# Layer 2's outputs as three interleaved parts, and layer 3's tables, clearing and first loads beside its norms

## The diff under test

The outputs of layer 2 become three generators, the readout and the two halves, each running through all four batches. Three strings give, for each engine, the order in which the generators take their steps. The readout has PSUM banks 0 and 1, each half three banks; a half's two up products share one. `xs` and `xn_all` get a second buffer each. The `pick` table becomes one column for each expert, broadcast as the matmul's weights. In layer 3 the attention's buffers are allocated before the norms, and the norms' buffers lie inside them; tables and clearing are woven beside the norms, and the closing meeting becomes waits for named lines.

```diff
-    s.pick = sb([P, E2, P])
+    s.pick = sb([P, E2])
-        o.xs = sb([P, TB], BF16)
+        o.xs = [sb([P, TB], BF16) for _ in range(2)]
-    s.xn_all = sb([P, T])
+    s.xn_all = [sb([P, T]) for _ in range(2)]
-    run(outputs2_pe(k, s, keep))
-    run(outputs2_act(k, s, keep))
-    run(outputs2_dve(k, s, keep))
+    side_by_side3_pe(k, s)
+    side_by_side3_act(k, s)
+    side_by_side3_dve(k, s)
...
+def moe2_banks(half):
+    return 2 + 3 * half, 3 + 3 * half, 4 + 3 * half
...
+    def pick(x):
+        mm(bank(ps, bb), s.pick[:, x:x + 1].broadcast_to([P, P]), o.combT[:], start=True, stop=True)...
...
     for x in range(E2):
+        yield
         pe.wait_ge(v, "scaled", b, x)
         if x:
-            pe.wait_ge(a, "hid", b, x - 1)
+            pe.wait_ge(a, "hid", b, x - 1, 1)
-        for j in range(2):
-            mm(ps[0:F2S[j], b0 + 2 + j, :], s.up[:, x, j * P:j * P + F2S[j]], o.xs[:], ...)
+        mm(bank(ps, bc), s.up[:, x, 0:P], o.xs[x % 2][:], ...)
         if x + 1 < E2:
+            yield
+            pick(x + 1)
+        yield
+        pe.wait_ge(a, "hid", b, x, 0)
+        mm(ps[0:F2S[1], bc, :], s.up[:, x, P:F2], o.xs[x % 2][:], ...)
...
+TURNS3_PE = (
+    "rabrrrrrrrraabbarrabrababarbbaaabbbrbraaaabbbbaaababbbaaababbbaaababbbaaababbbaaabbababababarrbraababrabab"
...
+LETTERS3 = {"r": "readout", "a": "half0", "b": "half1"}
...
+def side_by_side3_pe(k, s):
+    in_turn(TURNS3_PE, {"readout": each_batch(lambda b: readout2_pe(k, s, b)), "half0": each_batch(lambda b: moe2_pe(k, s, 0, b)),
+                        "half1": each_batch(lambda b: moe2_pe(k, s, 1, b))}, LETTERS3)
...
 def tables3_pool(k, s):
-    nc.gpsimd.memset(s.rel_b[:], 0.0).then_inc(*g.mark())
-    for r in range(R):
-        nc.gpsimd.memset(s.bias[r][:], 0.0).then_inc(*g.mark())
-    for z in range(2):
-        nc.gpsimd.memset(s.q[z][:], 0.0).then_inc(*g.mark())
-        nc.gpsimd.memset(s.k[z][:], 0.0).then_inc(*g.mark("zero"))
+    nc.gpsimd.memset(s.rel_b[:], 0.0).then_inc(*g.mark("rel_b"))
+    for x in (s.q[0], s.k[0], s.k[1], *s.bias):
+        nc.gpsimd.memset(x[:], 0.0).then_inc(*g.mark("zero", 0))
+    for m in range(2 * B):
+        k.pool.wait_ge(k.queue(f"cut_stored{m % 2}"), m)
+    nc.gpsimd.memset(s.q[1][:], 0.0).then_inc(*g.mark("zero", 1))
...
+def prepare3_sp(k, s, keep):
+    sp, loads, tables = k.nc.sync, k.queue("c3_loads"), tables3_sp(k, s)
+    sp.dma_start(s.wq, ...); sp.dma_start(s.wk, ...)
+    next(tables)
+    sp.dma_start(keep.x_d, k.xT[:]).then_inc(*k.queue("x_stored").mark("all"))
     for m in range(2 * B):
         k.sp.wait_ge(k.line("cut3_dve"), "lo", 2 * m + 1)
         sp.dma_start(keep.cut_d[m // 2, m % 2].rearrange("c p t -> p c t"), s.cut[m % 2])...
+        if m in (4, 6):
+            next(tables, None)
+    run(stack_sp(k, s, keep, 0))
...
-    run(woven(norms3_act(k, s, keep), cuts3_act(k, s, keep)))
-    run(woven(norms3_dve(k, s, keep), cuts3_dve(k, s, keep)))
-    k.meet()
+    run(woven(norms3_act(k, s, keep), cuts3_act(k, s, keep), tables3_act(k, s)))
+    run(woven(norms3_dve(k, s, keep), cuts3_dve(k, s, keep), tables3_dve(k, s)))
+    tables3_pool(k, s)
+    for line in ("norm3_pe", "norm3_act", "norm3_dve", "cut3_pe", "cut3_act", "cut3_dve", "made3_act", "made3_dve"):
+        for engine in (k.pe, k.act, k.dve, k.pool, k.sp):
+            engine.wait_ge(k.line(line))
```

More of the change, by code:

```diff
@@ L1880, with in_turn @@
            "r": "rec", "b": "back", "c": "turns", "w": "experts", "q": "turn0", "x": "x"}
-def in_turn(turns, parts):
+def in_turn(turns, parts, letters=LETTERS):
     for letter in turns:
-        next(parts[LETTERS[letter]], None)
+        next(parts[letters[letter]], None)
     for part in parts.values():
@@ L2099, in outputs2_read_sp @@
             sp.dma_start(chunks(s.zx[:, 1, j]), of_batch(keep.xconv[:, j], b)).then_inc(*xc.mark(b))
-        if b:
[L2101 to L2110, removed]
-    for j in range(2):
[L2112 to L2123, removed]
@@ L2126, in readout2_act @@
[L2126 to L2142, removed]
-    act.wait_ge(e, "var", b)
-    k.loaded = None
-    nc.scalar.activation(s.stat[:, 0], ps[:, 4, 0:2], ACT.Sqrt, bias=k.eps5[:]).then_inc(*a.mark("root", b))
@@ L2148, in readout2_dve, with readout2_lines @@
-def readout2_dve(k, s, keep, b):
-    nc, dve, ps = k.nc, k.dve, k.ps
-    e, a, v = k.line("out2_pe"), k.line("out2_act"), k.line("out2_dve")
+        if b >= 2:
+            for h in range(2):
+                k.sp.wait_ge(k.line(f"moe2{h}_pe"), "shared", b - 2, 1)
+                k.sp.wait_ge(k.line(f"moe2{h}_dve"), "scaled", b - 2, E2 - 1)
+        sp.dma_start(chunks(s.xn_all[b % 2][:]), of_batch(keep.xn, b)).then_inc(*k.queue(f"xn_back{b % 2}").mark(b))
+def readout2_lines(k):
+    return k.line("out2_pe"), k.line("out2_act"), k.line("out2_dve")
@@ new lines, in readout2_pe @@
+def readout2_pe(k, s, b):
+    nc, pe, ps, (e, a, v) = k.nc, k.pe, k.ps, readout2_lines(k)
+    mm = nc.tensor.matmul
+    for n in range(4):
+        j, h = n // 2, n % 2
+        yield
+        if n >= 2:
+            pe.wait_ge(a, "y", b, n - 2)
+        elif b:
+            pe.wait_ge(v, "mean", b - 1)
+            pe.wait_ge(a, "root", b - 1)
+        mm(bank(ps, n % 2), s.read_w[:, j * P:(j + 1) * P], s.ret[:, b, h * TB:h * TB + TB], start=True, stop=True).then_inc(
+            *e.mark("y", b, n))
+    yield
+    pe.wait_ge(v, "sum", b)
+    mm(ps[:, 0, 0:2], s.group[:], s.stat[:, 0], start=True, stop=True).then_inc(*e.mark("mean", b))
+    yield
+    pe.wait_ge(v, "sum2", b)
+    mm(ps[:, 1, 0:2], s.group[:], s.stat[:, 1], start=True, stop=True).then_inc(*e.mark("var", b))
@@ new lines, in readout2_act @@
+def readout2_act(k, s, b):
+    nc, act, ps, (e, a, v) = k.nc, k.act, k.ps, readout2_lines(k)
+    for n in range(4):
+        j, h = n // 2, n % 2
+        yield
+        act.wait_ge(e, "y", b, n)
+        if b:
+            act.wait_ge(k.line("moe20_pe"), "out", b - 1)
+            act.wait_ge(k.line("moe21_pe"), "out", b - 1)
+        nc.scalar.activation(s.y[:, j, h * TB:h * TB + TB], bank(ps, n % 2), ACT.Copy, accum_out=s.sums[:, j, h:h + 1]).then_inc(
+            *a.mark("y", b, n))
+    for n in range(4):
+        j, h = n // 2, n % 2
+        yield
+        act.wait_ge(v, "mean", b)
+        act.wait_ge(a)
+        nc.scalar.activation(s.sq[:], s.y[:, j, h * TB:h * TB + TB], ACT.Square, bias=s.ab[:, 1, j:j + 1],
+                             accum_out=s.sums[:, j, h:h + 1]).then_inc(*a.mark("y2", b))
+    yield
+    act.wait_ge(e, "var", b)
+    k.table(ROOT)
+    nc.scalar.activation(s.stat[:, 0], ps[:, 1, 0:2], ACT.Sqrt, bias=k.eps5[:]).then_inc(*a.mark("root", b))
@@ L2151, in readout2_dve @@
+def readout2_dve(k, s, b):
+    nc, dve, ps, (e, a, v) = k.nc, k.dve, k.ps, readout2_lines(k)
     tt = nc.vector.tensor_tensor
-    dve.wait_ge(a, "y", b)
+    yield
+    dve.wait_ge(a, "y", b, 3)
     tt(s.stat[:, 0], s.sums[:, :, 0], s.sums[:, :, 1], ALU.add).then_inc(*v.mark("sum", b))
+    yield
     dve.wait_ge(e, "mean", b)
-    nc.vector.tensor_scalar(s.ab[:, 1], ps[:, 4, 0:2], -1.0, None, ALU.mult).then_inc(*v.mark("mean", b))
+    nc.vector.tensor_scalar(s.ab[:, 1], ps[:, 0, 0:2], -1.0, None, ALU.mult).then_inc(*v.mark("mean", b))
+    yield
@@ L2179, in moe2_lines @@
     return k.line(f"moe2{half}_pe"), k.line(f"moe2{half}_act"), k.line(f"moe2{half}_dve")
+def moe2_banks(half):
+    return 2 + 3 * half, 3 + 3 * half, 4 + 3 * half
 def moe2_pe(k, s, half, b):
-    nc, pe, ps, b0, o = k.nc, k.pe, k.ps, 4 * half, s.half[half]
+    nc, pe, ps, (ba, bb, bc), o = k.nc, k.pe, k.ps, moe2_banks(half), s.half[half]
     e, a, v = moe2_lines(k, half)
-    mm, xn, cols = nc.tensor.matmul, s.xn_all[:, half * TB:(half + 1) * TB], slice(half * TB, half * TB + TB)
+    mm, xn, cols = nc.tensor.matmul, s.xn_all[b % 2][:, half * TB:(half + 1) * TB], slice(half * TB, half * TB + TB)
+    def pick(x):
+        mm(bank(ps, bb), s.pick[:, x:x + 1].broadcast_to([P, P]), o.combT[:], start=True, stop=True).then_inc(
+            *e.mark("pick", b, x))
+    yield
@@ L2186, in moe2_pe @@
     pe.wait_ge(k.line("out2_dve"), "y", b)
     if b:
[L2188 to L2190 removed]
+        pe.wait_ge(a, "rounded", b - 1, E2 - 1)
     for j in range(2):
[L2192 to L2195 removed]
@@ L2196, in moe2_pe @@
-    yield from steps(3)
+        mm(bank(ps, ba), s.out_w[:, j], s.y[:, j, cols], start=(j == 0), stop=(j == 1)).then_inc(*e.mark("out", b))
+    yield
+    pe.wait_ge(k.queue(f"xn_back{b % 2}"), b)
+    if b:
+        pe.wait_ge(v, "scaled", b - 1, E2 - 1)
+    for t in range(NT):
+        mm(ps[:, bb, t * E2:(t + 1) * E2], xn[:, t * P:(t + 1) * P], s.wr[:], start=True, stop=True).then_inc(*e.mark("logits", b))
+    yield
+    if b:
+        pe.wait_ge(a, "hid", b - 1, E2 - 1, 1)
+    mm(bank(ps, bc), s.sup[:, 0:P], xn, start=True, stop=True).then_inc(*e.mark("shared", b, 0))
@@ L2197, in moe2_pe @@
+    yield
     pe.wait_ge(v, "comb", b)
     for t in range(NT):
```

(204 more changed lines are left out.)

40 lines of the change are left out of this document (27 added, 13 removed).

## The computation

```python
# layer 2, output half, for each batch
y  = retrieved @ readout_w
y  = (y - mean) * rsqrt(var + 1e-5) * gn_w + gn_b       # mean, var over time and group
y  = y * silu(z) + D_param * x_conv
s  = xn + y @ out_w
# mixture of 8 experts, 2 of them for each token, hidden size 176
score = sigmoid(xn @ gate_w.T);  choose top 2 of score + expert_bias
h  = bf16(relu((xn * score_e) @ w_up[e].T)) ** 2         # bf16 products
moe = sum over chosen e of bf16(h @ w_down[e].T) + relu(xn @ shared_up.T) ** 2 @ shared_down.T
x  = x + s * silu(moe)
# layer 3
xn = layernorm(x)
q, k, v = xn @ Wq.T, xn @ Wk.T, xn @ Wv.T                # 16 heads of 8
qk = (q @ k.T + skewed(q @ rel_embed.T)) / sqrt(8) - 1e9 * upper_triangle
s  = softmax(qk) @ v @ Wp.T + bp
x  = x + s * silu(ffn(xn))
```

## Baseline

| what | value |
|---|---|
| time, median of 3 runs | 3511.08 us (3501.28 to 3514.46) |
| the profiled execution's own time / its span | 3514.53 us / 3512.5 us |
| granted TensorE clock, mean | 0.839 |
| PE busy | 2471.9 us (70%) |
| DVE busy | 2562.8 us (73%) |
| ACT busy | 1625.3 us (46%) |
| POOL busy | 521.3 us (15%) |
| layer 2's outputs | about 1971 to 2310 us of the span |
| layer 3's norms, tables, first loads | about 2310 to 2434 us |

### One profiled run, no edit

How to read it: one execution, slowest core, us unless ns; L and a number is a source line. 1 busy time by engine, 2 the same in 40 slices (tenths; PEclk the granted TensorE clock), 3 DMA queues, 4 the chain that set the end, 5 groups by cost and what they waited for, 6 DMA issues and landing times.

```text
span 3512.5 us, 39858 instructions
## 1 busy us (share of the span) xinstructions
PE 2471.9 (70%) x13729; PEld 1342.2 (38%) x13729; DVE 2562.8 (73%) x5553; ACT 1625.3 (46%) x3180; POOL 521.3 (15%) x530
## 2 busy tenths in 40 slices
PE   3697968778687795867540377761787778778778
PEld 1343333333333343333210122221555555556554
DVE  3495989989999899998966466651566666666663
ACT  1336244362443534344132144461666666666662
POOL 0000303003030120302002000003222212121210
PEclk9798978879787797877755678785899999999999
DMA  2011001011011010101000311014776777677651
GB/s 67 2 29 42 27 31 27 24 35 32 27 27 30 27 37 19 30 25 29 23 18 13 107 30 30 7 73 106 208 218 200 209 219 213 202 215 200 206 150 50
DMA packets 312976, 286.92 MB, mean 82 GB/s; under 512 B 16476, under 2 KB 286446, under 8 KB 311206
## 3 DMA queue, kind: packets, MB, share of 16 engines
q1 hardware_dynamic: 312774, 284.38, 28.1%
HBM read 151.48 MB, written 124.45 MB: 79 GB/s over the span
## 4 chain that ended last, share of the span: by engine, by line
DVE 40%; PE 26%; ACT 14%; issue 14%; POOL 3%; DMA 2%; SPq 1%; DVEq 0%; POOLq 0%; ACTq 0%
DVE t L2542 4%; PE banks L2565 3%; PE banks L2609 3%; ACT t L2477 2%; DVE t L1017 2%; DVE t L1169 2%; DVE t L952 1%; PE banks L2526 1%; ACT L144 1%; DVE t L807 1%; DVE t L808 1%; ACT t L1395 1%; POOL t L2509 1%; DVE t L1700 1%; DVE t L1704 1%
## 5 line engine op out<-in xcount | busy, mean ns | idle before, releaser
L2542 DVE CUSTOM_DVE_ANT_0 t<-banks,t 128x896 f32<-128x896 f32 (+7 forms) x512 | 381.7, 753 | 159.4 <-PE banks L2528 75.7
L2565 PE MATMUL banks<-ident,t 128*128 128x128 f32 x2304 | 389.8, 290 | 133.2 <-ACT xT L2580 47.5
L2553 ACT ACTIVATE t<-t 128x896 f32<-128x896 f32 (+7 forms) x512 | 398.8, 779 | 174.0 <-DVE t L2542 173.4
L2565 PEld LDWEIGHTS banks<-ident,t 128*128 128x128 f32 x2304 | 258.4, 144 | 240.7 <-ACT xT L2580 63.5
L2509 POOL TENSOR_TENSOR t<-t 128x512 f32<-128x512 f32 x96 | 122.4, 1274 | 798.3 <-DMA t<-relative_scratch 754.2
L2526 PE MATMUL banks<-t 128*128 128x512 bf16 (+3 forms) x768 | 215.1, 335 | 9.3 <-DVE t L2542 9.3
L548 POOL TENSOR_TENSOR t<-t 128x512 f32<-128x512 f32 x28 | 48.1, 1719 | 913.6 <-ACT t L520 913.6
L1085 PE MATMUL banks<-t 128*128 128x512 f32 x256 | 145.1, 651 | 40.4 <-DVE t L1165 31.5
L1740 ACT ACTIVATE t<-t 128x16 f32<-128x16 f32 x256 | 82.6, 323 | 184.6 <-DVE t L1704 142.9
L1119 ACT ACTIVATE t<-banks 128x512 f32<-128x512 f32 x128 | 76.5, 598 | 192.6 <-PE banks L1085 192.4
L2594 DVE COPY xT<-banks 128x512 f32<-128x512 f32 (+1 forms) x192 | 123.7, 644 | 42.5 <-PE banks L2565 42.5
(11 more groups left out here) (452 smaller groups left out, 6032.7 us busy)
## 6 DMA issues: line engine op xcount, KB each, us to landing
relative_scratch<-t SPq DMA_DIRECT2D x128, 512.0 KB, 5.2
t<-relative_scratch SPq DMA_DIRECT2D x128, 512.0 KB, 4.4
relative_scratch<-t SPq DMA_DIRECT2D x128, 256.0 KB, 5.4
t<-in_wmoe SPq DMA_DIRECT2D x64, 384.0 KB, 3.1
t<-relative_scratch SPq DMA_DIRECT2D x80, 256.0 KB, 3.0
t<-cut_scratch SPq DMA_DIRECT2D x192, 64.0 KB
t<-t SPq DMA_DIRECT2D x16, 512.0 KB, 4.2
cut_scratch<-t SPq DMA_DIRECT2D x8, 768.0 KB, 3.4
```

The lines of the kernel that those rows point to most:

```text
L2542: nc.vector.tensor_tensor_reduce(s.s[z][:, 0:n], ps[:, b0:b0 + 1 + i // 4, :].rearrange("p b n -> p (b n)")[:, 0:n], s.bias[r][:, j, WIDE ...
L2553: nc.scalar.activation(s.s[z][:, 0:n], s.s[z][:, 0:n], ACT.Exp, scale=-1.0, bias=s.least[:, z:z + 1]).then_inc(*a.mark("weights", u))
L2565: nc.tensor.transpose(ps[:, 4 + c % 2, (t - lo) * P:(t - lo + 1) * P], s.s[u % NS][:, t * P:(t + 1) * P], k.ident[:]).then_inc(*e.mark("tu ...
```

## Timing with the edit

Change in run time: -3.0%.

The changed kernel takes 3403.9 us (median of 4 runs, 3392.93 to 3411.51) beside 3509.43 us before. The ratio is 0.9699, 95% interval 0.9666 to 0.9732: about 105 us less. The profiled execution has a span of 3409.5 us beside 3512.5 us.

What follows compares the result with a forecast made beforehand. It took the DVE's work to set layer 2's batches, and clearing and table loads to delay layer 3's first product. 3511 - 56 - 31 = 3424 us, range 3385 to 3465; faster 0.95.

Steps and rivals of the forecast that it cites:

- 56 us from layer 2: Layer 2's outputs: with readout and other half's routing under the experts, about 340 us become 284 us, 56 us less.
- 31 us from layer 3: Layer 3, norms to first attention product: 41 us saved, less 10 us of stretched norms, leaving 31 us.
- The batch of 61 us: Layer 2's outputs: the DVE's 53 us of work a batch, at 87% busy, makes about 61 us a batch.
- set it aside as shrinking: Layer 2's outputs: the PE's 64 us a batch shrinks, since readout and routing ran at clocks of 0.50 and 0.76.
- The uncovered 40 us: Layer 2's outputs: first readout and routing, some 35 us, and last gate, about 5 us, added to 4 x 61.
- 41 us saved: Layer 3 behind the norms: clearing and table loads move beside them, only 24 stack loads, about 25 us, stay behind.
- The price: Layer 3's norms: DVE stalls under POOL's clearing and 6 us of table work may stretch them by 10 us.
- The way to end slower: Layer 2's experts: shared bank and fixed order could stretch 32 pairs from 4.5 to 8 us, 3536 us; slower 0.03.

## Review

### Why the prediction was right, and where its reasons were not

The prediction was 3424 us with 56 us from layer 2 and 31 us from layer 3; measured were 3403.9 us, 69 and 31 us by the traces, and 2.5 us ahead of them.

**The main cause** is that three of layer 2's four readouts left the path. With the same banks and buffers, but each readout again standing alone between the halves of two batches, the kernel took 3457.0 us in place of 3403.9, and the outputs 323.0 us in place of 272.5: 50.5 of the 69 us. A readout stood alone for 23 us with the DVE busy 11 us and TensorE at a granted clock of 0.50; under the halves it costs about 5 us. The other 18.8 us stay when the order is undone. They come with the rest of the layer 2 part (steps, banks, second buffers, the narrower `pick` table), which no run takes apart: the halves then hold the path for 54.5 to 57.4 us instead of 61.4 to 64.3, some five of these seven because a readout begins before the writes of the batch ahead of it. The layer 2 part alone made the kernel 70 us faster.

**The batch of 61 us: the right size for the wrong reason.** The prediction divided the DVE's 53 us of work by the 87% that it reached in the experts. The batches do take 61 to 64 us. But with four DVE operations left out of each later readout, 4 us of its busy time in a batch, two batches took 61.5 and 60.2 us beside 61.5 and 62.7, and with the readouts standing alone the halves took 57 us at a DVE busy for 41. The DVE is not what bounds them; that its quotient came to 61 us was luck. TensorE is the busier engine, 56.7 of 61.5 us, where the prediction had set it aside as shrinking (it did shrink, from 64.3 us). Within the experts the DVE held 46.5% of the chain of waits before the change and nothing after it, TensorE 16% before and 63.5% after. Whether TensorE is the bound is open: with 14 of a batch's 16 pick products left out TensorE lost its clock and the batch grew to 67 us.

**The uncovered 40 us: the mis-sized term.** The prediction added 35 us for the first readout and routing and 5 us for the last gate to four whole batches. Only the first readout, 22.7 us, stands outside: a batch of 62 us, counted from its first output product, already contains its routing, and the last one its gate. That is 17 us counted twice; four batches at 62.4 us instead of 61 take 6 us back, which leaves the 11 to 12 us by which the outputs came out shorter than 284 us (272.5).

**Layer 3: both terms held.** The clearing and the table loads moved beside the norms, and the way from the last cut to the attention's first product fell from 66.2 to 26.5 us (41 us saved were predicted, 39.7 measured). With the clearing of q, k and the bias buffers put back behind the norms it was 43.5 us, so that clearing is 17 of the 39.7; the other 22.7, the twelve table loads and the rest of the clearing among them, was not taken apart. The price was foreseen at 10 us and measured at 8.6: the norms went from 54.9 to 63.5 us, and 6.7 of that vanished when POOL no longer cleared those buffers beside them. The prediction had read one operation of 3.5 us under the clearing; the dearest one turned out to be the first on the norms' path, the scaling of the query weights, 6.4 us instead of 0.23.

**The way to end slower** did not come: two up products in one bank did not stretch the experts. A pair takes 4.39 us on the chain of waits, beside 4.51 before.

**Nothing was given back later.** From the attention's first product to the end both kernels take 1078 us.

### What to carry to other kernels

A stage that leaves every engine half idle is worth nearly its whole length once it is laid under the neighbouring stage: here 18 of 23 us for each readout. When reckoning such a pipeline, count the fill from the first instruction to the point from which the period is measured, and nothing twice; and take a period from a busy share only after asking whether that engine would bind with less work. Before moving buffer clearing beside other work, look which DVE operation comes first on that path: one scaling of 0.23 us, caught under a clearing of 6.9 us, made 3.7 of the 6.7 us that the clearing cost the norms here, by single executions that scatter by some 3 us.
